# Second cross attention: the softmax row sums come out of the exponentials, their reciprocals are spread and transposed once a batch, and the copies of P stand between the exponentials

## The chip, the cores and the metric

The kernel runs on one core of one Trainium2 chip. Five engines work side by side, each through its own list of instructions in order: PE (TensorE, the matmuls; PEld is its weight loads), ACT (ScalarE), DVE (VectorE), POOL (GpSimd) and SP (SyncE, which issues DMAs). They wait for each other on semaphores. The metric is the device time of one execution in microseconds (us), as a median over runs.

## The reference, cut to what matters

x is 32 batches of 128 tokens with 128 channels; ctx is 32 batches of 77 tokens with 128 channels.

```
x = x + L0_xattn(ctx, layernorm(x))      # first cross attention, 16 heads of 64   (stage a)
x = x + L0_ffn(layernorm(x))             # 8 experts, top 2                        (stage b)
x = x + L1_xattn(layernorm(x), ctx, ctx, mask)   # second cross attention          (stage c)
x = x + L1_ffn(layernorm(x))             # two layers of local attention + FFN     (stages d, f)

def L1_xattn(q, k, v, mask):             # 16 heads of 8 channels
    query, key, value = proj(q, w_q), proj(k, w_k), proj(v, w_v)
    scores = query @ key^T / sqrt(8), masked            # 128 x 77 for each head
    attn = softmax(scores)                              # over the 77 keys
    return (attn @ value, heads side by side) @ w_o.T
```

## The kernel before, in words

The stages a, b, c, d, f run one after the other with a small overlap at the seams. The change is in stage c. There the 32 batches run as a software pipeline: in step i every engine handles several batches at different ages, and `it.b(lag)` is the batch that is `lag` steps old. Each engine's order within a step is written out by hand in `c_tensor`, `c_scalar`, `c_vector` and `c_pool`, and the only links between engines are semaphores. Four PSUM slots of two banks each, R[0] to R[3], are shared by everything: scores of heads 0 to 7 lie in R[2] (half a), those of heads 8 to 15 in R[3] (half b), the transposed P of either half goes through R[1], and R[0] holds the projections, the output of the attention and small transposes.

For one batch the work goes like this, with the lines in question:

- Lag 1 and 2: VectorE adds the two gathered expert answers to X (`X<-c_yg`, L1439), takes the layernorm's statistics and writes the normalized tokens `ac_xn` (L744). TensorE transposes them (L1372) and VectorE copies them out as `c_xT` (L1478).
- Lag 3: TensorE projects query, key and value into R[0] (L1344 to L1346). ScalarE copies them out (`c_qTh`, `c_kh`, `c_vz`, L1400 to L1404; the last of them signals `ac_v`). VectorE makes the low halves and the key blocks from that (`c_qTl`, L1452, to `c_kbl`, L1461, which signals `c_sp`).
- Lag 4: TensorE adds the mask and the scores into R[2] and R[3] (L1328, L1333). VectorE takes the negative maximum over the keys for 8 heads at a time (`largest`, `c_nm`, L1420). ScalarE then takes the exponential of 8 heads, one instruction for each head (`exponentials`, `c_p`, L734), first half a, after the evacuations of lag 3 half b.
- Lag 5: TensorE transposes P, 8 heads at a time, into R[1] (L1314), and ScalarE copies each half out as `c_pT` (L1390); the second half can be transposed only when the copy of the first has emptied R[1]. TensorE then multiplies P with the values (L1360) and P with a matrix of ones `onesz` (L1365), which gives the row sums already spread over the 8 channels of each head and transposed. VectorE takes the reciprocal of the sums (`c_rcT`, 128x128, L1473), multiplies (`c_oT`, L1475).
- Lag 6: TensorE applies the output projection (L1376), and VectorE adds to X (L1480) and takes the statistics for the next stage.

In a step ScalarE's order is: copy of P half a, copy of P half b, exponentials half a, evacuations of lag 3, exponentials half b. VectorE's order is: `ac_xn`, maximum a, maximum b, the expert sum and statistics, the low halves and key blocks, then (behind one wait for L1376, which is the last matmul of TensorE's step) `c_rcT`, `c_oT`, `c_xT`, the addition to X and its statistics.

`exponentials` is a helper which all attention stages call; `warm` is a 128x2 scratch tile on which an activation is run only to have the function's table loaded.

Of the kernel before, what the change touches and what calls it, by code (L numbers as in the profile page):

```python
# [13 lines left out]
ACT = mybir.ActivationFunctionType  # L14
AX = mybir.AxisListType

NB = 32
T = 128
D = 128
SK = 77  # L20
# [3 lines left out]
H1, DH1 = 16, 8  # L24
# [83 lines left out]
def count(b, j=1, k=1, base=0):  # L108

    return (b + base) * k + j  # L110


def program(nc, out, x_in, ctx_in, mask_in, wq0_in, wkv0_in, wo0_in, nrm0_in, wg_in, w1e_in, w3e_in, w2e_in,
            l1_in, wqkv_in, qks_in, wol_in, lng_in, w1l_in, b1l_in, w2l_in,
            ident_in, band_in, rot_in, keyi_in, head_in):
    with ExitStack() as ctx:
# [7 lines left out]
        def at(name, shape, dt=F32):  # L124
            size = 2 if dt == BF16 else 4
            for n in shape[1:]:
                size *= n
            t = nc.alloc_sbuf_tensor_at(name, shape, dt, offset=room[0])
            room[0] += (size + 31) // 32 * 32
            assert room[0] <= nc.sbuf_usable_end, name  # L130
            return t


        R = [ctx.enter_context(nc.psum_tensor(f"slot{i}", [128, 2, 512], F32)) for i in range(4)]
# [8 lines left out]
        eps = at("eps", [128, ST, 2])  # L143
        rs = at("rs", [128, NB])
        ident = at("ident", [128, 128])
# [2 lines left out]
        bandb = at("bandb", [128, 4, 128], BF16)  # L148
        mask = at("mask", [128, SK], I32)
        maskb = at("maskb", [128, 4, SK], BF16)  # L150
        onesz = at("onesz", [128, 4, 4, DH1])
        nhalf = at("nhalf", [128, 32])
        warm = at("warm", [128, 2])
        head = at("head", [128, 4])
# [92 lines left out]
        a = {}  # L247
# [26 lines left out]
        c_ = {}  # L274
# [9 lines left out]
        c_["vz"] = at("c_vz", [128, 4, 4, 4 * 40])  # L284
        c_["nm"] = at("c_nm", [128, 16])
        c_["p"] = at("c_p", [128, 2, 16, SK])
        c_["rcT"] = at("c_rcT", [128, 128])
        c_["pT"] = at("c_pT", [128, 16, 128])
        c_["oT"] = at("c_oT", [128, 2, 128])
# [46 lines left out]
        def S(name):  # L336
            if name not in made:
                made[name] = sem(name)
            return made[name]
# [57 lines left out]
        def split_dve(e):  # L397

            e.memset(zero[:], 0.0).then_inc(S("zeros"), 1)
            e.memset(eps[:, :, 0:1], 0.0).then_inc(S("eps"), 1)  # L400
            e.memset(eps[:, :, 1:2], LN_EPS).then_inc(S("eps"), 1)
            e.memset(nhalf[:], -0.5).then_inc(S("eps"), 1)
            e.wait_ge(S("eps"), 3)
            e.memset(onesz[:], 0.0).then_inc(S("const"), 1)
            e.memset(a["kb"][:], 0.0).then_inc(S("const"), 1)
            for n, ((hi, lo), w) in enumerate(((wq0, 1024), (wkv0, 512))):
                e.wait_ge(S("high"), n + 1)
                e.tensor_tensor(lo[:], stage[:, n, 0:w], hi[:].bitcast(F32), ALU.subtract).then_inc(S("split"), 1)
            e.memset(r_["Ms"][:], 0.0).then_inc(S("r_Ms"), 4)
            first_stats(e, 0)  # L410
            e.wait_ge(S("const_in"), 16 * N_CONST)
            e.tensor_scalar(maskb[:], mask[:].unsqueeze(1).to_broadcast([128, 4, SK]), 0.0, BAND, ALU.is_equal, ALU.mult)\
                .then_inc(S("const"), 1)
            e.tensor_tensor(a["wqk"][:], nrm0[:, 0:1], nrm0[:, 1:2], ALU.mult).then_inc(S("const"), 1)
            e.wait_ge(S("const"), 4)
            for j in range(4):
                e.memset(onesz[:, j, j, :], 1.0).then_inc(S("c_const"), 1)

        def first_stats(e, n):

# [49 lines left out]
        def a_tensor(e):  # L470

            e.wait_ge(S("split"), 2)
            e.wait_ge(S("const"), 4)
            e.wait_ge(S("counted"), 9)

            def router(it):
# [250 lines left out]
                    e.activation(r_["dn"][:], r_["dl"][:], ACT.Exp).then_inc(S("r_ex"), 1)  # L727
            return tiles

        def exponentials(e, t, slot, half, nbank, nk, done, scale=None, head=lambda h: h):  # L730

            for k in range(2 * nbank):
                h = 2 * nbank * half + k
                i = e.activation(t["p"][:, h, :], R[slot][:, k // nbank, nk * (k % nbank):nk * (k % nbank) + nk], ACT.Exp,  # L734
                                 bias=t["nm"][:, h:h + 1], scale=1.0 if scale is None else scale[:, head(h):head(h) + 1])
            i.then_inc(done, 1)

        def normalize(e, t, h, nk):
# [552 lines left out]
        def c_tensor(e):  # L1291
            t = c_

            def body(it):
                if it.static and it.i == 2:
                    e.wait_ge(S("b_xl"), LAST + 1)
                    e.wait_ge(S("c_const"), 5)
                if it.static and it.i == 4:
                    e.wait_ge(S("b_gT"), LAST + 1)
                    e.wait_ge(S("b_ye"), LAST + 1)  # L1300
# [2 lines left out]
                for half, slot in ((0, 2), (1, 3)):  # L1303
                    b = it.b(5)
                    if b is not None:
# [7 lines left out]
                        for k in range(8):  # L1313
                            mm = e.transpose(R[1][0:SK, k // 4, 128 * (k % 4):128 * (k % 4) + 128],  # L1314
                                             t["p"][:, it.m(5, 2), 8 * half + k, :], ident[:])
                        mm.then_inc(S(("ac_PTa", "ac_PTb")[half]), 1)
                    b = it.b(4)
                    if b is not None:
# [18 lines left out]
                b = it.b(3)  # L1337
# [17 lines left out]
                if b is not None:  # L1355
                    e.wait_ge(S("ac_pTb"), count(b, base=NB))
                    for j in range(4):
                        for g in range(4):

                            mm = e.matmul(R[0][32 * g:32 * g + 32, 1, 0:128],  # L1360
                                          t["vz"][0:SK, it.m(5, 4), g, 32 * j:32 * j + 32], t["pT"][0:SK, 4 * g + j, :],
                                          start=(j == 0), stop=(j == 3))
                    for j in range(4):
                        for g in range(4):
                            mm = e.matmul(R[0][32 * g:32 * g + 32, 1, 384:512],  # L1365
                                          onesz[0:SK, j, :, :].rearrange("p a b -> p (a b)"), t["pT"][0:SK, 4 * g + j, :],
                                          start=(j == 0), stop=(j == 3))
                    mm.then_inc(S("ac_PV"), 1)
                b = it.b(2)
                if b is not None:  # L1370
                    e.wait_ge(S("ac_xn"), count(b, base=NB))
# [8 lines left out]
        def c_scalar(e):  # L1380
            t = c_

            def body(it):
                if it.static and it.i == 3:
                    e.wait_ge(S("c_const"), 5)
                b = it.b(5)
                if b is not None:
                    for half in range(2):
                        e.wait_ge(S(("ac_PTa", "ac_PTb")[half]), count(b, base=NB))
                        e.activation(t["pT"][0:SK, 8 * half:8 * half + 8, :].rearrange("p (a c) t -> p a (c t)", a=2),  # L1390
                                     R[1][0:SK, :, :], ACT.Copy).then_inc(S(("ac_pTa", "ac_pTb")[half]), 1)
                b = it.b(4)
                if b is not None:
                    p = {"p": t["p"][:, it.m(4, 2), :, :], "nm": t["nm"]}
                    e.wait_ge(S("ac_mxa"), count(b, base=NB))
                    exponentials(e, p, 2, 0, 4, SK, S("ac_expa"))
                b = it.b(3)
                if b is not None:
                    e.wait_ge(S("c_proj"), count(b))
                    e.activation(t["qT"][0][:, it.m(3, 2), :], R[0][:, 0, 0:128], ACT.Copy, scale=float(DH1) ** -0.5)  # L1400
                    e.activation(t["kh"][:], R[0][:, 0, 128:128 + SK], ACT.Copy)

                    vz = t["vz"][0:SK, it.m(3, 4), :, :].rearrange("p g (j k) -> p g j k", k=32 + DH1)[:, :, :, 0:DH1]
                    e.activation(vz, R[0][0:SK, 0, 256:384].rearrange("p (g j k) -> p g j k", g=4, k=DH1), ACT.Copy)\  # L1404
                        .then_inc(S("ac_v"), 1)
                b = it.b(4)
                if b is not None:
                    e.wait_ge(S("ac_mxb"), count(b, base=NB))
                    exponentials(e, p, 3, 1, 4, SK, S("ac_expb"))
            return body  # L1410

        def c_vector(e):
            t = c_
            e.wait_ge(S("r_w"), 11)

            def largest(b, half, slot):

                s = R[slot][:, :, 0:4 * SK].rearrange("p a (j k) -> p a j k", k=SK)
                e.wait_ge(S(("ac_Sa", "ac_Sb")[half]), count(b, base=NB))
                e.tensor_reduce(t["nm"][:, 8 * half:8 * half + 8], s, AX.X, ALU.max, negate=True)\  # L1420
                    .then_inc(S(("ac_mxa", "ac_mxb")[half]), 1)

            def body(it):
                b = it.b(2)
                if b is not None:
# [2 lines left out]
                b = it.b(4)  # L1428
                if b is not None:
                    largest(b, 0, 2)  # L1430
                    largest(b, 1, 3)
                b = it.b(1)
                if b is not None:
# [36 lines left out]
                    e.wait_ge(S("ac_PV"), count(b3, base=NB))  # L1470
                if b3 is not None:
                    e.wait_ge(S("ac_PV"), count(b3, base=NB))
                    e.reciprocal(t["rcT"][:], R[0][:, 1, 384:512]).then_inc(S("c_rcT"), 1)  # L1473
                    e.wait_ge(S("c_rcT"), count(b3))
                    e.tensor_tensor(t["oT"][:, it.m(5, 2), :], R[0][:, 1, 0:128], t["rcT"][:], ALU.mult).then_inc(S("ac_oTe"), 1)  # L1475
                if b0 is not None:
# [682 lines left out]
```

## Time and profile before

| | |
|---|---|
| median of 3 runs | 1619.96 us (1618.81 to 1622.97) |
| the profiled execution's own time | 1626.23 us |
| its span, first to last instruction | 1624.0 us |
| stage c, about | 610 to 870 us of the span |
| PE, DVE, ACT, POOL busy, share of the span | 91%, 76%, 69%, 56% |
| mean granted TensorE clock | 0.971 |

Busy shares are averages over stages with different limits, so a step of stage c has to be read by itself. In the rows below an entry gives the start in us, the duration, the engine, the line, and the tiles (written from read), with the number of like instructions merged into it; a bracket at the end gives the idle time before it and what ended that.

### The profile page before, as it was taken

How to read it: one execution, taken by the hardware profiler on the slowest of the kernel's cores; microseconds unless marked ns; L12 is line 12 of the kernel's file. 1: busy time of each engine (PE TensorE's matmuls, PEld its weight loads, DVE VectorE, ACT ScalarE, POOL GpSimd, SP SyncE). 2: the span in 40 equal slices, each digit the busy share in tenths (PEclk: the TensorE clock that was granted, in tenths of full speed). 3: DMA queues.
4: the chain of work that ended last, by engine and by line, in shares of the span. 5: the costliest groups of instructions: out<-in, count | busy, mean ns of one | idle time of the engine just before them, and what ended most of it. 6: DMA issues, size and time to landing. Idle time of an engine off the chain costs nothing.

```text
span 1624.0 us, 38573 instructions
## 1 busy us (share of the span) xinstructions
PE 1474.6 (91%) x12380; PEld 1219.6 (75%) x12443; DVE 1228.1 (76%) x3032; ACT 1122.2 (69%) x2666; POOL 913.9 (56%) x789
## 2 busy tenths in 40 slices
PE   4899999899888998999996899999898899999988
PEld 3677777677766876777774788888776788888866
DVE  6888888888856557888874788888666687877765
ACT  4887788688754556888782687877723678788732
POOL 4667778777842104555423677777501777777500
PEclk8999999999999997999995999999999999999999
DMA  9800000000012322100000000000000000000000
GB/s 380 323 2 7 11 10 10 10 17 11 11 53 75 86 73 63 37 18 18 18 8 7 12 15 15 14 15 15 10 11 5 4 17 14 15 15 14 11 23 35
DMA packets 75553, 61.29 MB, mean 38 GB/s; under 512 B 40256, under 2 KB 61120, under 8 KB 74688
## 3 DMA queue, kind: packets, MB, share of 16 engines
q1 hardware_dynamic: 71360, 51.69, 9.9%
q0 software_dynamic: 4096, 8.40, 1.7%
q8 instruction: 50, 0.82, 0.2%
q14 instruction: 47, 0.39, 0.1%
HBM read 21.30 MB, written 30.41 MB: 32 GB/s over the span
## 4 chain that ended last, share of the span: by engine, by line
PE 50%; DVE 31%; ACT 8%; issue 6%; POOL 4%; DMA 1%; DVEq 1%; SPq 0%; POOLq 0%; ACTq 0%
PE slot L1635 6%; PE slot L459 5%; PE slot L461 4%; PE slot L460 4%; PE slot L1618 4%; PE slot L1579 4%; PE slot L1653 3%; PE slot L1588 3%; ACT a_p L734 3%; DVE a_sum L851 3%; POOL a_rq L1097 3%; PE slot L1888 2%; DVE c_nm L1420 2%; DVE a_ssq L959 2%; PE slot L1629 2%
## 5 line engine op out<-in xcount | busy, mean ns | idle before, releaser
L1036 POOL TENSOR_TENSOR rs<-mv,nhalf 128x1 f32 (+1 forms) x160 | 99.9, 624 | 240.4 <-DVE mv L1031 173.3
L1804 POOL TENSOR_TENSOR d_A<-d_A,d_B 128x1024 f32<-128x1024 f32 x64 | 150.8, 2356 | 134.7 <-DVE d_B L1742 134.7
L1808 POOL TENSOR_TENSOR d_r<-d_vv,nhalf 128x16 f32<-128x16 f32 x64 | 186.5, 2914 | 48.4 <-DVE d_vv L1764 48.0
L734 ACT ACTIVATE d_p<-slot,d_nm,d_r 128x128 f32<-128x128 f32 x512 | 186.0, 469 | 27.9 <-DVE d_nm L1755 27.9
L734 ACT ACTIVATE a_p<-slot,a_nm,a_rq 128x77 f32<-128x77 f32 x512 | 163.9, 433 | 54.8 <-DVE a_nm L759 54.8
L734 ACT ACTIVATE c_p<-slot,c_nm 128x77 f32<-128x77 f32 x512 | 118.0, 363 | 8.5 <-DVE c_nm L1420 8.4
L1635 PE MATMUL slot<-d_v,d_pT 128*128 128x65 f32 x1024 | 121.8, 272 | 1.7 <-ACT d_pT L1672 1.7
L1635 PEld LDWEIGHTS slot<-d_v,d_pT 128*128 128x128 f32 x1024 | 119.4, 192 | 2.4 <-ACT d_pT L1672 2.1
L741 POOL TENSOR_TENSOR a_p<-a_p,a_rc 128x616 f32<-128x616 f32 x64 | 80.1, 1251 | 72.1 <-DVE a_rc L853 71.7
L1723 DVE TENSOR_TENSOR d_A<-slot,T 128x1024 f32<-128x1024 f32 x64 | 78.3, 1224 | 47.5 <-PE slot L1579 47.2
L1751 DVE TENSOR_REDUCE slot<-slot 128x8 f32<-128x1024 f32 x64 | 78.9, 1232 | 28.9 <-PE slot L1618 26.3
L1097 POOL TENSOR_TENSOR a_rq<-a_vvq,nhalf 128x16 f32<-128x16 f32 x32 | 95.0, 2968 | 1.8 <-DVE a_vvq L966 1.8
L1390 ACT ACTIVATE c_pT<-slot 77x1024 f32<-77x1024 f32 x64 | 67.0, 1047 | 41.6 <-PE slot L1314 41.6
L1683 ACT ACTIVATE d_oT<-slot 128x512 f32<-128x512 f32 x64 | 38.2, 597 | 78.8 <-PE slot L1629 78.8
L613 PE MATMUL slot<-a_kb,a_qT 128*128 128x154 f32 x512 | 81.4, 303 | 8.3 <-DVE a_pT L894 7.2
L1916 ACT ACTIVATE f_gl<-slot,b1l 128x512 f32<-128x512 f32 (+1 forms) x48 | 32.9, 684 | 77.4 <-PE slot L461 77.4
L1518 POOL DMA_INDIRECT c_yg<-answers,c_gi x64 | 64.3, 1005 | 36.7 <-POOL c_gi L1514 26.3
L1052 POOL DMA_INDIRECT routed<-r_xn,r_ps x64 | 65.0, 1016 | 34.0 <-issue 21.7
L1579 PE MATMUL slot<-ident,d_A 128*128 128x128 f32 x512 | 72.9, 288 | 11.6 <-ACT d_p L734 11.6
L1618 PEld LDWEIGHTS slot<-d_qT 64*128 64x128 f32 x1024 | 62.2, 187 | 27.5 <-issue 27.5
L1664 ACT ACTIVATE d_qT<-slot 128x1024 f32<-128x1024 f32 x64 | 65.7, 1027 | 24.4 <-PE slot L1579 24.4
L613 PEld LDWEIGHTS slot<-a_kb,a_qT 128*128 128x128 f32 x512 | 70.5, 192 | 16.0 <-DVE a_pT L894 14.0
(288 smaller groups left out, 4565.1 us busy)
## 6 DMA issues: line engine op xcount, KB each, us to landing
routed<-zero SPq DMA_DIRECT2D x2, 9216.0 KB, 49.2
b_x<-routed SPq DMA_DIRECT2D x80, 64.0 KB, 1.8
answers<-b_y SPq DMA_DIRECT2D x40, 128.0 KB, 1.9
X<-in_x SPq DMA_DIRECT2D x2, 1024.0 KB, 7.4
d_zx<-Z SPq DMA_DIRECT2D x64, 32.0 KB
H<-Z SPq DMA_DIRECT2D x64, 32.0 KB
out<-f_o SPq DMA_DIRECT2D x8, 256.0 KB, 2.0
d_zx<-Z SPq DMA_DIRECT2D x64, 31.8 KB
```

The source lines that it names most:

```text
L459: e.matmul(o, ws[1], xs[0], start=True, stop=False)
L613: mm = e.matmul(R[slot][:, k // 2, 2 * SK * (k % 2):2 * SK * (k % 2) + 2 * SK], a["qT"][:, c, :], a["kb"][:, it.m(2, 2), c // 2, :], start ...
L734: i = e.activation(t["p"][:, h, :], R[slot][:, k // nbank, nk * (k % nbank):nk * (k % nbank) + nk], ACT.Exp, bias=t["nm"][:, h:h + 1], sca ...
L741: return e.tensor_tensor(p, p, t["rc"][:, h].unsqueeze(2).to_broadcast([128, h.stop - h.start, nk]), ALU.mult)
L1036: return e.tensor_tensor(rs[:, bass.ds(b, 1)], mv[:, bass.ds(b, 1), 1:2].rearrange("p a b -> p (a b)"), nhalf[:, 0:1], ALU.pow)
L1097: e.tensor_tensor(a["rq"][:, it.m(1, 2), :], a["vvq"][:], nhalf[:, 0:16], ALU.pow).then_inc(S("a_rq"), 1)
L1579: mm = e.transpose(R[2][:, c // 4, 128 * (c % 4):128 * (c % 4) + 128], t["A"][:, it.m(4, 2), 128 * c:128 * c + 128], ident[:])
L1618: mm = e.matmul(R[2][:, h % 2, 128 * (h // 2):128 * (h // 2) + 128], t["qT"][o:o + DL, h // 2, :], t["qT"][o:o + DL, 4 + h // 2, :], start ...
L1635: mm = e.matmul(R[3][:, h // 4, 65 * (h % 4):65 * (h % 4) + 65], t["pT"][:, 4 * (h % 2) + h // 2, :], t["v1"][:, it.m(5, 4), h, :], start= ...
L1751: e.tensor_reduce(R[1][:, 0, 0:8], R[2][:].rearrange("p a (j k) -> p a j k", k=128), AX.X, ALU.max, negate=True)\
L1804: e.tensor_tensor(t["A"][:, p, :], t["A"][:, p, :], t["B"][:, p, :], ALU.add).then_inc(S("d_key"), 1)
L1808: e.tensor_tensor(t["r"][:, it.m(2, 4), :], t["vv"][:, p, :], nhalf[:, 0:16], ALU.pow).then_inc(S("d_key"), 1)
```

## The change

The row sums are no longer made by TensorE. Each exponential of stage c gets an `accum_out`, so that ScalarE writes the sum of its 77 results into one column of `c_sum`. In the next step VectorE (`shares`, between maximum a and maximum b) takes the reciprocal of the 16 sums (128x16) and copies it to `c_rx`, each value 8 times (128x128). TensorE transposes that once (128x128), in the place of the 32 matmul instructions with `onesz`. VectorE then copies the transposed reciprocals out of PSUM, where it took the 128x128 reciprocal before. In ScalarE's step the order becomes: copy of P half a, exponentials a, copy of P half b, evacuations of lag 3, exponentials b. The matrix `onesz` and its memsets at the start go, and an exponential on `warm` is put at the start of step 3.

```diff
-        onesz = at("onesz", [128, 4, 4, DH1])
+        c_["sum"] = at("c_sum", [128, 2, 16])
+        c_["rc"] = at("c_rc", [128, 16])
+        c_["rx"] = at("c_rx", [128, 16, DH1])
...
-        def exponentials(e, t, slot, half, nbank, nk, done, scale=None, head=lambda h: h):
+        def exponentials(e, t, slot, half, nbank, nk, done, scale=None, head=lambda h: h, total=None):
...
-                                 bias=t["nm"][:, h:h + 1], scale=1.0 if scale is None else scale[:, head(h):head(h) + 1])
+                                 bias=t["nm"][:, h:h + 1], scale=1.0 if scale is None else scale[:, head(h):head(h) + 1],
+                                 accum_out=None if total is None else total[:, h:h + 1])
...  c_tensor
-                    for j in range(4):
-                        for g in range(4):
-                            mm = e.matmul(R[0][32 * g:32 * g + 32, 1, 384:512],
-                                          onesz[0:SK, j, :, :].rearrange("p a b -> p (a b)"), t["pT"][0:SK, 4 * g + j, :],
-                                          start=(j == 0), stop=(j == 3))
-                    mm.then_inc(S("ac_PV"), 1)
+                    e.wait_ge(S("c_rx"), count(b))
+                    e.transpose(R[0][:, 1, 384:512], t["rx"][:].rearrange("p a b -> p (a b)"), ident[:]).then_inc(S("ac_PV"), 1)
...  c_scalar
+                if it.static and it.i == 3:
+                    e.activation(warm[:], eps[:, 0, :], ACT.Exp)
+                b4, b5 = it.b(4), it.b(5)
+                for half in range(2):
+                    if b5 is not None:
+                        e.wait_ge(S(("ac_PTa", "ac_PTb")[half]), count(b5, base=NB))
                         e.activation(t["pT"][0:SK, 8 * half:8 * half + 8, :].rearrange("p (a c) t -> p a (c t)", a=2),
                                      R[1][0:SK, :, :], ACT.Copy).then_inc(S(("ac_pTa", "ac_pTb")[half]), 1)
+                    if half == 0 and b4 is not None:
+                        p = {"p": t["p"][:, it.m(4, 2), :, :], "nm": t["nm"]}
+                        total = t["sum"][:, it.m(4, 2), :]
+                        e.wait_ge(S("ac_mxa"), count(b4, base=NB))
+                        exponentials(e, p, 2, 0, 4, SK, S("ac_expa"), total=total)
...
-                    exponentials(e, p, 3, 1, 4, SK, S("ac_expb"))
+                    exponentials(e, p, 3, 1, 4, SK, S("ac_expb"), total=total)
...  c_vector
+            def shares(b, m):
+                e.wait_ge(S("ac_expa"), count(b, base=NB))
+                e.wait_ge(S("ac_expb"), count(b, base=NB))
+                e.reciprocal(t["rc"][:], t["sum"][:, m, :]).then_inc(S("c_rc"), 1)
+                e.wait_ge(S("c_rc"), count(b))
+                e.tensor_copy(t["rx"][:], t["rc"][:].unsqueeze(2).to_broadcast([128, 16, DH1])).then_inc(S("c_rx"), 1)
...
                     largest(b, 0, 2)
+                b = it.b(5)
+                if b is not None:
+                    shares(b, it.m(5, 2))
+                b = it.b(4)
+                if b is not None:
                     largest(b, 1, 3)
...
-                    e.reciprocal(t["rcT"][:], R[0][:, 1, 384:512]).then_inc(S("c_rcT"), 1)
+                    e.tensor_copy(t["rcT"][:], R[0][:, 1, 384:512]).then_inc(S("c_rcT"), 1)
```

## Rows read from the trace of the kernel before

**Rows 1.** The page: busy us and share of the span, by engine.
```profile
PE 1474.6 (91%) x12380; PEld 1219.6 (75%) x12443; DVE 1228.1 (76%) x3032; ACT 1122.2 (69%) x2666; POOL 913.9 (56%) x789
```

**Rows 2.** Chain of waits, 737 to 753 us: shares of the stretch by line.
```profile
by line: DVE c_nm L1420 22.1%; issue 16.3%; DVE c_rcT L1473 11.0%; DVE X L1439 7.9%; DVE c_kbl L1461 5.9%; DVE st L1484 5.7%; DVE ac_xn L744 5.4%; DVE st L1443 3.8%; DVE c_oT L1475 3.6%; DVE c_qTl L1452 3.6%; DVE agg L1029 3.6%; DVE X L1480
```

**Rows 3.** Timeline of one step, 738 to 747 us (start, us, engine, line, instruction).
```profile
738.72 1.50 DVE L1420 TENSOR_REDUCE c_nm<-slot 128x8 f32<-128x616 f32 x2
...
739.55 1.84 ACT L734 ACTIVATE c_p<-slot,c_nm 128x77 f32<-128x77 f32 x8 [0.20 <-DVE c_nm L1420]
...
739.88 1.08 PE L1360 MATMUL slot<-c_pT,c_vz 77*32 77x128 f32 x32
...
740.78 1.06 PE L1365 MATMUL slot<-c_pT,onesz 77*32 77x128 f32 x32
...
741.23 0.33 ACT L1400 ACTIVATE c_qTh<-slot 128x128 fp32r<-128x128 f32 x1
...
741.77 0.33 PE L1372 MATMUL slot<-ident,ac_xn 128*128 128x128 f32 x1
...
741.85 0.29 DVE L1452 SCALAR_TENSOR_TENSOR c_qTl<-slot,c_qTh 128x128 fp32r<-128x128 f32 x1
741.93 0.39 PE L1376 MATMUL slot<-l,c_oT 128*128 128x128 f32 x2
...
742.97 0.95 DVE L1473 RECIPROCAL c_rcT<-slot 128x128 f32<-128x128 f32 x1
...
745.62 1.02 ACT L1390 ACTIVATE c_pT<-slot 77x1024 f32<-77x1024 f32 x1 [1.19 <-PE slot L1314]
...
745.79 1.50 DVE L1420 TENSOR_REDUCE c_nm<-slot 128x8 f32<-128x616 f32 x2
```

**Rows 4.** Timeline of a step in the second half of the stage.
```profile
782.82 1.50 DVE L1420 TENSOR_REDUCE c_nm<-slot 128x8 f32<-128x616 f32 x2
...
787.21 0.94 DVE L1473 RECIPROCAL c_rcT<-slot 128x128 f32<-128x128 f32 x1
...
790.27 1.50 DVE L1420 TENSOR_REDUCE c_nm<-slot 128x8 f32<-128x616 f32 x2
```

**Rows 5.** Groups of VectorE instructions, whole span: count, busy us, mean ns.
```profile
L1473 DVE RECIPROCAL c_rcT<-slot 128x128 f32<-128x128 f32 x32 | 30.4, 949 | 15.0 <-PE slot L1376 15.0
...
L853 DVE RECIPROCAL a_rc<-a_sum 128x8 f32<-128x8 f32 x64 | 13.0, 203 | 2.2
...
L1478 DVE COPY c_xT<-slot 128x128 f32<-128x128 f32 x32 | 8.9, 280 | 0.0
...
L988 DVE RECIPROCAL r_w<-r_w 128x32 f32<-128x32 f32 x1 | 0.4, 353 | 0.0
```

**Rows 6.** ScalarE's timeline, 1175 us: its smallest instruction and the next.
```profile
1175.80 0.20 ACT L1699 ACTIVATE warm<-eps 128x2 f32<-128x2 f32 x1
1175.91 1.01 ACT L1672 ACTIVATE d_pT<-slot 128x1024 f32<-128x1024 f32 x1
```

**Rows 7.** Groups of ScalarE instructions, 637 to 853 us: the exponentials.
```profile
L734 ACT ACTIVATE c_p<-slot,c_nm 128x77 f32<-128x77 f32 x471 | 108.7, 364 | 5.5 <-DVE c_nm L1420 5.4
```

**Rows 8.** ScalarE's timeline where stage c begins.
```profile
613.50 0.28 ACT L1400 ACTIVATE c_qTh<-slot 128x128 fp32r<-128x128 f32 x1 [4.20 <-PE slot L1346]
...
614.16 1.28 ACT L734 ACT_TABLE_LOAD   x1
618.45 1.84 ACT L734 ACTIVATE c_p<-slot,c_nm 128x77 f32<-128x77 f32 x8 [3.00 <-DVE c_nm L1420]
```

**Rows 9.** VectorE's timeline: the maximum of batch 2, half a.
```profile
633.63 0.79 DVE L1420 TENSOR_REDUCE c_nm<-slot 128x8 f32<-128x616 f32 x1
```

**Rows 10.** Timeline of the stage's last exponentials: the maximum of batch 31 first.
```profile
848.64 0.79 DVE L1420 TENSOR_REDUCE c_nm<-slot 128x8 f32<-128x616 f32 x1
...
848.98 1.02 ACT L1390 ACTIVATE c_pT<-slot 77x1024 f32<-77x1024 f32 x1 [1.19 <-PE slot L1314]
...
849.90 3.50 ACT L734 ACTIVATE c_p<-slot,c_nm 128x77 f32<-128x77 f32 x16
850.14 1.08 PE L1360 MATMUL slot<-c_pT,c_vz 77*32 77x128 f32 x32 [0.32 <-ACT c_pT L1390]
```

**Rows 11.** Chain of waits, 752 to 900 us: a piece of the last batch.
```profile
871.63 1.71 PE slot L1365 x32
```

**Rows 12.** Stretches: PE, PEld, DVE, ACT, POOL busy us, granted clock, DMA share, GB/s.
```profile
614.00:617.00 3.00, 1.17 (x6) 0.71 (x8) 1.96 (x9) 1.42 (x2) 1.99 (x5) 0.50 0.95 390
...
640.00:740.00 100.00, 93.06 (x1391) 75.42 (x1395) 89.27 (x259) 81.46 (x281) 52.09 (x81) 1.00 0.09 25
```

More of the change, by code:

```diff
@@ L403, in split_dve @@
             e.wait_ge(S("eps"), 3)
-            e.memset(onesz[:], 0.0).then_inc(S("const"), 1)
             e.memset(a["kb"][:], 0.0).then_inc(S("const"), 1)
@@ L414, in split_dve @@
             e.tensor_tensor(a["wqk"][:], nrm0[:, 0:1], nrm0[:, 1:2], ALU.mult).then_inc(S("const"), 1)
-            e.wait_ge(S("const"), 4)
-            for j in range(4):
-                e.memset(onesz[:, j, j, :], 1.0).then_inc(S("c_const"), 1)
         def first_stats(e, n):
@@ L472, in a_tensor @@
             e.wait_ge(S("split"), 2)
-            e.wait_ge(S("const"), 4)
+            e.wait_ge(S("const"), 3)
             e.wait_ge(S("counted"), 9)
@@ L1296, in body @@
                     e.wait_ge(S("b_xl"), LAST + 1)
-                    e.wait_ge(S("c_const"), 5)
+                    e.wait_ge(S("c_const"), 1)
                 if it.static and it.i == 4:
@@ L1362, in body @@
                                           start=(j == 0), stop=(j == 3))
-                    for j in range(4):
-                        for g in range(4):
-                            mm = e.matmul(R[0][32 * g:32 * g + 32, 1, 384:512],
-                                          onesz[0:SK, j, :, :].rearrange("p a b -> p (a b)"), t["pT"][0:SK, 4 * g + j, :],
-                                          start=(j == 0), stop=(j == 3))
-                    mm.then_inc(S("ac_PV"), 1)
+                    e.wait_ge(S("c_rx"), count(b))
+                    e.transpose(R[0][:, 1, 384:512], t["rx"][:].rearrange("p a b -> p (a b)"), ident[:]).then_inc(S("ac_PV"), 1)
                 b = it.b(2)
@@ L1384, in body @@
                 if it.static and it.i == 3:
[L1385 to L1389, printed above, removed]
+                    e.wait_ge(S("c_const"), 1)
+                if it.static and it.i == 3:
[4 more added lines that the diff above has]
+                        e.wait_ge(S(("ac_PTa", "ac_PTb")[half]), count(b5, base=NB))
                         e.activation(t["pT"][0:SK, 8 * half:8 * half + 8, :].rearrange("p (a c) t -> p a (c t)", a=2),
                                      R[1][0:SK, :, :], ACT.Copy).then_inc(S(("ac_pTa", "ac_pTb")[half]), 1)
[L1392 to L1396, printed above, removed]
+                    if half == 0 and b4 is not None:
[3 more added lines that the diff above has]
+                        exponentials(e, p, 2, 0, 4, SK, S("ac_expa"), total=total)
                 b = it.b(3)
```

## The prediction

> **What bounds the kernel now.** I read the page first. TensorE looks like the bound with 91% of the span [rows 1], but that is a mean over stages with different limits, so I went to stage c, where the change is. The chain of waits there runs through VectorE: nearly all lines of that stretch are VectorE's, with the maximum `c_nm` ahead (22.1%) and the reciprocal `c_rcT` next (11.0%) [rows 2]. Then I read one step in the timeline. It lasts 745.79 - 738.72 = 7.07 us from maximum to maximum [rows 3], and in the second half of the stage 790.27 - 782.82 = 7.45 us [rows 4], on average 7.26. The stage has 29 such intervals, from the maximum of batch 2 at 633.63 to that of batch 31 at 848.64, 215.0 us in all [rows 9, 10]. What a step gains or loses counts 29 times.
>
> The reader is to see in the step who waits for whom. ScalarE stands idle once, 1.19 us in front of the second copy of P, so its own work is 7.07 - 1.19 = 5.88 us. VectorE goes from instruction to instruction. The two meet at one place: the maximum a ends at 738.72 + 0.79 = 739.51, ScalarE starts the exponentials at 739.55, evacuates from 741.23, and VectorE's `c_qTl`, which needs the evacuations, starts at 741.85 [rows 3, 9]. In the same 2.3 us VectorE has done maximum b and the expert sum. So today the trip maximum, exponentials, evacuation, VectorE is just hidden behind VectorE's own list. Whatever lengthens it shows in every step.
>
> **The change, part by part.** *The new order on ScalarE* puts the second copy of P between exponentials a and the evacuations. That removes the idle 1.19 us, which was not the bound, and lengthens the trip, which is. The trip is now, without any price for the sums: 0.04 us from the maximum's end to the exponentials; 741.23 - 739.55 = 1.68 for the eight; 1.02 for the copy [rows 3]. From the copy's end to P times V are 850.14 - 850.00 = 0.14 us [rows 10]. From there 740.78 - 739.88 = 0.90 until the next group can start; that is now the one transpose of `c_rx`, which I price as the transpose of `ac_xn`, 741.93 - 741.77 = 0.16 to its follower, so 0.16 twice and 0.39 for the output projection [rows 3]. VectorE's last list begins only behind that projection, 0.04 later. Together 1.79 from the copy's end.
>
> *On VectorE* this last list starts with a copy instead of the reciprocal: 949 ns become 280, the price of `c_xT`, which has the same shape and also comes out of PSUM [rows 5]: 0.67 less. From its start to the end of the next maximum it was 745.79 + 0.79 - 742.97 = 3.61 us [rows 3, 9], so now 2.94; in the second half 790.27 + 0.79 - 787.21 = 3.85, so 3.18 [rows 4]. The closed trip is 0.04 + 1.68 + 1.02 + 1.79 + 2.94 = 7.47 us against 7.07, and 7.71 against 7.45: on average +0.33 a step. The path over the evacuations is about 0.15 shorter and hides behind this one.
>
> *The two new VectorE instructions* cost 0.25 (a 128x16 reciprocal, between 203 ns for 128x8 and 353 for 128x32 [rows 5]), a wait of some 0.03 on its own result, and 0.28 for the spread copy, as `c_xT`: 0.56 against the 0.67 that go, so VectorE's own list stays at about 7 us. I cost them at nothing, because VectorE now has idle time while ScalarE does the copy: if that cover goes, they are those 0.56 us. They wait for exponentials b of the step before, which end before ScalarE's first copy of this step; queued behind them are maximum b and the expert sum, both needed well after. The transpose's wait for `c_rx` is over 4 us early.
>
> *TensorE* loses 32 instructions a batch, some 0.83 us (741.77 - 740.78 less 0.16 [rows 3]); that is in the 1.79 above.
>
> *The sums* (`accum_out`) are the open price. No instruction of this trace writes one. Call it x for each exponential: 8x lies on the trip, 16x on ScalarE's own list. Below, x is 0. The nearest rows are ScalarE's smallest instruction, 128x2: it lasts 0.20 us and lets its follower start after 0.11 [rows 6]. If the sum is written by an instruction of its own, x is 0.11 where it overlaps so, and 0.20 where it doesn't. Worse, exponentials now overlap: one lasts 0.364 us [rows 7], but eight take 1.68, 0.21 each. A read that starts only once the exponential is over would cost 0.364 + 0.11 - 0.21 = 0.264, and with its full duration 0.354. I take x = 0.155, the middle of 0.11 and 0.20, because a scalar for each partition is nearest to the 128x2 row.
>
> The Trainium skill, in "VectorE: DVE Perf Modes", section "Two Vector instructions with no wait between them", says that on VectorE an operation that also writes out its accumulator is two instructions, the main one and a read; no row here shows whether ScalarE does likewise, but if so, it speaks against this change, which has 512 of them. "ScalarE: Activation LUTs", section "What ACT_TABLE_LOAD costs", has 186 ns plus 0.833 ns per element for an ACTIVATE with immediate operands, of which some 93 ns overlap with a neighbour; the 0.20 us of [rows 6] agree. By these figures, as an estimate, x would be 0.093 and the sum +31 us instead of the one below.
>
> *The rest* is free. The table load moves from 614.16 into the 4.20 us that ScalarE idles before 613.50; today it hides in the 3.00 us before 618.45 [rows 8]. If that cover were gone it would be 1.28 us, once. The memsets at the start are off the path. At the end of the stage the copy of batch 30 now waits for exponentials a of batch 31: it ends at 849.43 + 0.04 + 1.68 + 8x + 1.02 = 853.4 instead of 850.0, 3.4 us later [rows 10]; against that stand the matmuls with ones of the last two batches, 0.83 and, at half speed, 1.71 - 0.32 = 1.4 [rows 11], and two reciprocals, 1.34. Net -0.2: nothing.
>
> **The sum.** A step grows by 0.33 + 8 x 0.155 = 1.57 us, to 8.83 on average; ScalarE's own list, 5.88 + 16 x 0.155 = 8.36, stays below. 29 x 1.57 = +46 us: the profiled execution's 1626.2 us become 1672. That execution lies 6.3 us above the median of the runs, 1619.96, to which I add the same: 1666 us. The two ends of the likely x give +35 (0.11) and +56 (0.20).
>
> **The rivals.** *The sums are dear, and ScalarE becomes the bound.* From x = 0.214 on, where 7.59 + 8x = 5.88 + 16x, its own list decides. With 0.264 a step is 10.1 us, +2.84, +82: 1702 us; with 0.354 +124: 1744. For it speaks that nothing shows a read can overlap the exponential whose sum it reads; against it, that all neighbours on ScalarE overlap.
>
> *The sums are free.* Then only the longer trip is left, +10 less 1 at the stage's end: 1629 us. Nothing in the trace excludes it.
>
> *Faster: VectorE stays the bound and gets shorter.* With x = 0, VectorE's list loses up to 0.67 - 0.20 - 0.03 - 0.20 = 0.24 us where the new instructions overlap their neighbours; 29 steps give -7, the end of the stage -1: 1612 us. It decides only if the trip of 7.47 us is shorter than VectorE's 6.83, so 0.64 of it would have to be a wait that isn't there. The place to look is the 1.79 behind the copy, which I took from neighbours' starts.
>
> *TensorE's clock falls.* In 640 to 740 us it is granted in full (1.00, the 2.4 GHz level) at 93% busy; after a thin stretch it was 0.50 (1.2 GHz) at 614 to 617, with 1.17 of 3 us busy [rows 12]. The new step has 0.83 us less TensorE work and is longer: 0.93 x 7.41 - 0.83 = 6.1 of 7.41 + 1.57 = 8.98, 68% busy. If that drops the clock, the 0.90 + 0.71 us of TensorE on the trip double: +46 more, 1712 us. "TensorE: Matmul & The Clock Gate" of the Trainium skill, section "Part 1: The HAM clock gate (the "warmup" mystery)", has the slow clock as the default that activity lifts; the two rows agree.
>
> **How the numbers follow.** Chances: forecast 50%, dear sums 21%, free sums 15%, faster 9%, clock 5%. The range 1627 to 1702 us takes in the free case and the forecast, and the dear one up to 0.264; outside are the faster case, the dearer third of the dear one (7%) and nearly all of the clock's, about 2 in 10. A measurement of this kernel tells a difference of about 0.3%, 5 us, from none. Faster than that: 8%, the ninth hundredth of that case falling within. Within: that one and a third of the free case, 6%. Slower: 86%.
>
> **What would show it.** Right: ScalarE has extra entries or a wider spacing between exponentials (0.21 now), by 0.11 to 0.20 us; its 1.19 us stall before the second copy is gone; VectorE idles behind L1376 or the evacuations once a step; the steps last 8.4 to 9.2 us. Dear: ScalarE has no gap in a step. Free: spacing 0.21 still, steps of 7.6. Wrong altogether: VectorE without a gap in steps under 7, or a granted clock of 0.5 within the stage. The first thing that would make it wrong is x; the second is an evacuation or a projection that starts earlier than the row it was priced by.

## The result, and the profile after

The changed kernel takes 1688.17 us in the median of 8 runs (1684.82 to 1689.66), the kernel before 1620.66 beside it (8 runs): a ratio of 1.0415, 95% interval 1.040 to 1.043, or +67.5 us. The forecast was +46. The profiled execution has a span of 1684.3 us, 60.3 more than before.

The page after, busy us and share of the span by engine, and ScalarE's groups between 640 and 900 us, which answer to [rows 1] and [rows 7]:

```profile
PE 1498.1 (89%) x11388; PEld 1234.4 (73%) x11451; DVE 1226.5 (73%) x3091; ACT 1166.7 (69%) x3179; POOL 910.7 (54%) x789
```

```profile
L732 ACT ACTIVATE c_p<-slot,c_nm 128x77 f32<-128x77 f32 x428 | 132.2, 349 | 34.1 <-DVE c_nm L1417 34.1
L732 ACT ACTIVATION_READ_ACCUMULATOR c_p<-slot,c_nm 128x1 f32 x429 | 99.3, 231 | 0.0
```

TensorE has 992 recorded instructions less, and yet more busy time: its instructions got slower. ScalarE has 513 more, 512 of them a new kind, the read of the accumulator, one behind each exponential. And ScalarE now waits 34.1 us for the maximum, where it waited 5.4.

One step of the new order in the timeline, at 763 to 770 us, against [rows 3]:

```profile
763.47 0.80 DVE L1417 TENSOR_REDUCE c_nm<-slot 128x8 f32<-128x616 f32 x1 [0.89 <-PE slot L1332]
...
764.30 0.33 ACT L732 ACTIVATE c_p<-slot,c_nm 128x77 f32<-128x77 f32 x1 [1.23 <-DVE c_nm L1417]
...
764.52 0.19 ACT L732 ACTIVATION_READ_ACCUMULATOR c_p<-slot,c_nm 128x1 f32 x1
764.62 0.32 ACT L732 ACTIVATE c_p<-slot,c_nm 128x77 f32<-128x77 f32 x1
...
766.72 1.03 ACT L1387 ACTIVATE c_pT<-slot 77x1024 f32<-77x1024 f32 x1
...
767.89 1.08 PE L1359 MATMUL slot<-c_pT,c_vz 77*32 77x128 f32 x32 [1.77 <-ACT c_pT L1387]
...
769.18 0.39 PE L1371 MATMUL slot<-l,c_oT 128*128 128x128 f32 x2
...
769.60 0.29 DVE L1482 COPY c_rcT<-slot 128x128 f32<-128x128 f32 x1
```

The reader is to see the trip as it was laid out: maximum, exponentials a, second copy, P times V, projection, VectorE. The eight exponentials now take 766.72 - 764.30 = 2.42 us where they took 1.68 [rows 3]: x, the price of one sum, is 0.74 / 8 = 0.0925 us. ScalarE's 1.19 us stall before the second copy is gone in such a step, but ScalarE stands 1.23 us in front of the exponentials instead, and TensorE 1.77 us in one piece in front of P times V.

What I had given 5% is in the stretches (columns as in [rows 12]): the granted clock fell within the stage.

```profile
640.00:740.00 100.00, 84.42 (x742) 66.96 (x742) 67.22 (x215) 77.06 (x381) 38.99 (x60) 0.74 0.07 21
740.00:840.00 100.00, 81.90 (x774) 64.69 (x773) 68.28 (x223) 76.41 (x381) 38.84 (x63) 0.82 0.05 14
```

A mean of 0.74 and 0.82 is a mixture of the two levels, 1.2 and 2.4 GHz; [rows 12] had 1.00 in the same first stretch. The lengths of the steps show both. From maximum a to maximum a of the next batch, on VectorE's timeline:

```profile
654.30 0.80 DVE L1417 TENSOR_REDUCE c_nm<-slot 128x8 f32<-128x616 f32 x1 [0.80 <-PE slot L1332]
...
662.59 0.79 DVE L1417 TENSOR_REDUCE c_nm<-slot 128x8 f32<-128x616 f32 x1
```

That step, at the full clock, has 8.29 us. The chain of waits through it is the trip as it was laid out, through VectorE's last list to the next maximum (start, us, what):

```profile
654.30 0.81 DVE c_nm L1417
...
655.14 2.56 ACT c_p L732 x16
657.70 0.89 ACT c_pT L1387
...
658.72 1.08 PE slot L1359 x32
...
660.43 0.30 DVE c_rcT L1482
...
662.33 0.34 DVE ac_xn L743
```

As stretches, that step, the one in front of it and the one behind it (columns as in [rows 12]):

```profile
643.41:654.30 10.89, 10.89 (x75) 8.66 (x76) 6.25 (x21) 7.44 (x37) 3.69 (x6) 0.52 0.05 13
654.30:662.59 8.29, 6.25 (x76) 4.97 (x77) 6.28 (x21) 7.22 (x37) 3.00 (x4) 1.00 0.06 18
662.59:672.08 9.49, 7.62 (x74) 6.14 (x73) 6.38 (x22) 7.20 (x37) 3.94 (x7) 0.82 0.05 14
```

In the step granted 0.52 TensorE is recorded busy from end to end. At the slow level the chain of waits goes another way round, here at 701 to 711 us (start, us, what):

```profile
702.34 0.81 DVE c_nm L1417
...
703.18 2.56 ACT c_p L732 x16
705.74 0.89 ACT c_pT L1387
...
706.76 1.08 PE slot L1359 x32
...
708.44 1.54 PE slot L1313 x8
709.97 0.52 PE slot L1327 x2
710.49 1.07 PE slot L1332 x4
```

From the copy on everything is TensorE's: P times V, then, without VectorE in between, the next batch's transposes of P (1.54 us for eight, 1.1 at the full clock), mask and scores, which VectorE's maximum waits for. Over the whole stage the 29 intervals, from batch 2 to batch 31, have (914.06 - 634.12) / 29 = 9.65 us on average, 2.24 more than before:

```profile
634.12 0.80 DVE L1417 TENSOR_REDUCE c_nm<-slot 128x8 f32<-128x616 f32 x1 [1.35 <-PE slot L1332]
...
914.06 0.80 DVE L1417 TENSOR_REDUCE c_nm<-slot 128x8 f32<-128x616 f32 x1 [1.07 <-PE slot L1332]
```

That is +64.9 us, more than the 60.3 of the span: behind the maximum of batch 31 lie 770.2 us, before 775.4. Plain steps at the full clock are 1.06 to 1.23 us longer than before (8.29 for 7.06, 8.46 for 7.40); 29 times that would be 31 to 36 us. As an estimate from these rows, about 30 us of the 64.9 lie in the steps of a lower granted clock.

### The profile page after: what moved, and what is told of

Read it like the earlier page. It is cut to its first block, busy times and chain, and to the rows that moved or that the text cites. A ratio compares the mean times of both kernels' runs of the same rounds, so it can differ in the third digit from the quotient of the medians.

```text
span 1684.3 us, 37196 instructions
## 1 busy us (share of the span) xinstructions
PE 1498.1 (89%) x11388; PEld 1234.4 (73%) x11451; DVE 1226.5 (73%) x3091; ACT 1166.7 (69%) x3179; POOL 910.7 (54%) x789
## 4 chain that ended last, share of the span: by engine, by line
PE 56%; DVE 22%; ACT 13%; issue 5%; POOL 4%; DMA 1%; DVEq 0%; SPq 0%; POOLq 0%; ACTq 0%
PE slot L1644 6%; PE slot L457 5%; ACT c_p L732 4%; PE slot L459 4%; PE slot L458 4%; PE slot L1627 4%; PE slot L1588 4%; PE slot L1662 3%; PE slot L1597 3%; ACT a_p L732 3%; PE slot L1313 3%; DVE a_sum L850 3%; POOL a_rq L1096 3%; PE slot L1359 2%; PE slot L1897 2%
## 5 line engine op out<-in xcount | busy, mean ns | idle before, releaser
L1035 POOL TENSOR_TENSOR rs<-mv,nhalf 128x1 f32 (+1 forms) x160 | 92.3, 577 | 308.6 <-DVE mv L1030 196.0
L732 ACT ACTIVATE c_p<-slot,c_nm 128x77 f32<-128x77 f32 x512 | 158.1, 349 | 42.1 <-DVE c_nm L1417 42.1
L732 ACT ACTIVATION_READ_ACCUMULATOR c_p<-slot,c_nm 128x1 f32 x512 | 118.2, 231 | 0.0
L1313 PE MATMUL slot<-ident,c_p 128*77 128x128 f32 x512 | 94.2, 345 | 7.8 <-ACT c_pT L1387 7.3
L1313 PEld LDWEIGHTS slot<-ident,c_p 128*77 128x77 f32 x512 | 80.2, 194 | 16.6 <-ACT c_pT L1387 12.8
L1417 DVE TENSOR_REDUCE c_nm<-slot 128x8 f32<-128x616 f32 x64 | 51.1, 798 | 48.3 <-PE slot L1332 48.2
L1359 PE MATMUL slot<-c_pT,c_vz 77*32 77x128 f32 x1024 | 44.5, 327 | 46.9 <-ACT c_pT L1387 46.9
```

Source lines behind the costliest of these rows:

```text
L1035: return e.tensor_tensor(rs[:, bass.ds(b, 1)], mv[:, bass.ds(b, 1), 1:2].rearrange("p a b -> p (a b)"), nhalf[:, 0:1], ALU.pow)
```

## The experiments

All times are medians, beside runs of the kernel before on the same chip (1619.9 to 1621.2).

**The changed kernel with more work on TensorE.** The theory: sums of 0.0925 us, a longer trip, and the clock. If the clock is a cause, work for work's sake in TensorE's idle gap has to make the kernel faster.

```diff
@@ c_tensor, in front of the wait for ac_pTb
+                if not it.static:
+                    for _ in range(12):
+                        e.transpose(R[0][:, 1, 384:512], ident[:], ident[:])
```

> The changed kernel with 12 more transposes of the identity on TensorE in each looped step, in the gap in front of P times V, into a PSUM area that is overwritten right after. Theory (the sums cost 0.093 us each on the trip, and the rest of the loss is TensorE's slow clock): the added work keeps the clock at 1.00 in the stage, the steps fall to 8.2 to 8.5 us, and the time to about 1652 us although TensorE does more. Rival (the clock is a symptom, the steps are long for another reason): the granted clock may rise, but the time stays at 1688 us or grows by the added work, up to 12 x 0.11 x 29 = +38.

Measured: 1661.49 us, ratio 1.0253 (1.0234 to 1.0271). That is 27 us faster than the changed kernel, with 12 transposes a step more to do. The stretches of that run:

```profile
640.00:740.00 100.00, 88.66 (x970) 71.94 (x971) 73.75 (x239) 84.13 (x421) 43.63 (x68) 0.93 0.08 23
740.00:840.00 100.00, 88.40 (x998) 71.89 (x996) 75.89 (x249) 86.09 (x437) 43.20 (x70) 1.00 0.06 16
```

The clock is back, nearly throughout, and the steps have the length of the trip: the maximum of one batch starts at 699.10, of the next at 707.30, 8.20 us. The rival fell. The time lies 9 us over the 1652 expected. The added transposes stand in the looped steps alone, and in unrolled steps at the stage's two ends the clock still falls. The last interval without them at the start, and the first with them:

```profile
644.84:655.81 10.97, 10.97 (x75) 8.75 (x76) 6.25 (x21) 7.46 (x37) 3.69 (x6) 0.52 0.05 13
655.81:664.02 8.21, 7.46 (x87) 6.07 (x88) 6.29 (x21) 7.24 (x37) 3.01 (x4) 1.00 0.07 18
```

The last three intervals have 9.51, 9.16 and 10.89 us at granted clocks of 0.82, 0.84 and 0.51. The kernel before has 7.15 us in the first of these four places and 7.11, 6.97 and 6.63 in the others; what they grew beyond the other steps is nearly all of the 9 us.

**The changed kernel without the sums**, first as it is, then with 8 transposes of the identity a step as above.

```diff
-                        exponentials(e, p, 2, 0, 4, SK, S("ac_expa"), total=total)
+                        exponentials(e, p, 2, 0, 4, SK, S("ac_expa"))
...
-                    exponentials(e, p, 3, 1, 4, SK, S("ac_expb"), total=total)
+                    exponentials(e, p, 3, 1, 4, SK, S("ac_expb"))
... c_vector, once
+                if it.static and it.i == 3:
+                    e.memset(t["sum"][:], 1.0).then_inc(S("c_fill"), 1)
```

> The changed kernel without accum_out: the sums are set to 1.0 once, so the output isn't normalized; all else stays. Theory (8 sums of 0.093 us on the trip, and the clock): steps of 7.5 to 7.7 us where the clock is full, 1630 us; TensorE's busy share is about 80%, so if the clock still falls in places, up to 1650. Rival (the sums are nearly all of the loss, the order none): 1615 to 1621 us. Rival (the order and the clock are nearly all): 1670 or more.

> The changed kernel without accum_out (the sums are set to 1.0 once, the output isn't normalized) and with 8 transposes of the identity a looped step on TensorE in front of P times V, overwritten right after. Theory (what is left of the loss without the sums is the longer trip, and the rest was the clock): the clock stays at 1.00, steps of 7.5 to 7.7 us, +10: 1630 us. Rival (the clock is no cause): 1647 us as without the added work, or more.

Measured: 1647.03 us, ratio 1.0184 (1.0155 to 1.0214), and 1630.63 us, ratio 1.0054 (1.0033 to 1.0075). With the clock held up (0.98 and 1.00 in the two stretches of 100 us) and no sums, what remains is the longer trip, and it costs the 10 us that it was worked out to; a step goes from 683.16 to 690.63, 7.47 us, and in the second half of the stage steps last 7.71, both as worked out:

```profile
683.16 0.79 DVE L1420 TENSOR_REDUCE c_nm<-slot 128x8 f32<-128x616 f32 x1
...
690.63 0.79 DVE L1420 TENSOR_REDUCE c_nm<-slot 128x8 f32<-128x616 f32 x1
```

So the four numbers stand in a row: before 1621; longer trip 1631; with the sums 1661, some 9 us of slow clock at the stage's ends among them; with the clock as it falls by itself 1688.

**The new order alone, in the kernel before.** The same hunk of `c_scalar` as in the change, without `total`.

> The kernel before with ScalarE's new order alone; no sums by ScalarE, the matmuls with ones and the reciprocal stay. Theory (the trip decides): from the second copy of P to the end of the next maximum now lie P times V, the ones, the projection and VectorE's last list, 0.04 + 1.68 + 1.02 + 2.62 + 3.61 = 8.97 us a step, +53 at a full clock, 1673 us, more with a slower clock. Rival (removing ScalarE's stall helps or is neutral): 1620 us or less.

Measured: 1711.46 us, ratio 1.0569 (1.0552 to 1.0587), the slowest of all. A step at the full clock:

```profile
665.29 0.79 DVE L1419 TENSOR_REDUCE c_nm<-slot 128x8 f32<-128x616 f32 x1
...
674.27 0.79 DVE L1419 TENSOR_REDUCE c_nm<-slot 128x8 f32<-128x616 f32 x1
```

8.98 us, where the trip was added up to 8.97. The rest over 1673 is the clock again (0.77 and 0.83 in the two stretches): most of the longer steps, of 11 us and more, were granted 0.56 to 0.71. So the clock falls with all of TensorE's work, too. The stall that the order removes was worth nothing by itself; the trip that it lengthens was worth all.

**The changed kernel with ScalarE's old order, and the kernel before with sums that nobody reads.**

```diff
@@ c_scalar of the changed kernel: both copies of P first, then
+                    total = t["sum"][:, it.m(4, 2), :]
+                    e.wait_ge(S("ac_mxa"), count(b, base=NB))
+                    exponentials(e, p, 2, 0, 4, SK, S("ac_expa"), total=total)
```

> The changed kernel with ScalarE's old order (both copies of P, then exponentials a); all else stays. Theory: ScalarE's list with its stall is 7.06 + 16 x 0.093 = 8.54 us a step, +37 over before at a full clock, 1658 us; with the stall at the slow clock (the 1.1 us transposes become 1.9) 9.4 us, 1683. Rival (the new order is what costs): 1640 us or less. Rival (the new order gains 1.19 us a step, as the stall it removes): 1688 + 29 x 1.19 = 1722.

> The kernel before, whose exponentials in the second cross attention also write their sums, which nobody reads; order, ones and reciprocal stay as they were. Theory: ScalarE's list with its stall, 7.06 us, grows by 16 x 0.093 to 8.54 us a step, +37: 1657 us where the clock stays full; TensorE has all its work, so the clock falls less than in the changed kernel. Rival (the sums cost what lies on the trip alone, 8 of 16): +0.74 a step less what VectorE's list hides, 1641 us.

Measured: 1671.14 us, ratio 1.0307 (1.0277 to 1.0337), and 1685.43, ratio 1.0418 (1.0389 to 1.0447). Steps at the full clock have 668.84 - 660.33 = 8.51 us in the first and 677.55 - 669.13 = 8.42 in the second, for 8.54 worked out: with the old order ScalarE's own list with its stall decides, and all 16 sums count. So with the sums the new order is the shorter one at the full clock (8.2 to 8.3), and yet the old order is 17 us faster in all, though its clock falls too (0.81 and 0.78). In the step at the full clock it leaves TensorE 1.02 us in one gap for 1.77; that this is the reason is argued, not shown. The second kernel, with all of TensorE's work, I had expected at 1657. The clock fell there too (0.89 and 0.82 in the two stretches): eight of the 29 steps were granted less than 0.9 and lasted 8.9 to 12.1 us, by an estimate from their lengths some 18 us more than if they had grown like the others. That is most of the 21 us by which the profiled execution, 1677.8, lies over 1657; the median lies 28 over it. So the sums alone cost 65 us in the old kernel, nearly as much as the whole change.

**The clock without a longer step.** The kernel before without the matmuls with ones.

```diff
-                    for j in range(4):
-                        for g in range(4):
-                            mm = e.matmul(R[0][32 * g:32 * g + 32, 1, 384:512],
-                                          onesz[0:SK, j, :, :].rearrange("p a b -> p (a b)"), t["pT"][0:SK, 4 * g + j, :],
-                                          start=(j == 0), stop=(j == 3))
...  c_vector
-                    e.reciprocal(t["rcT"][:], R[0][:, 1, 384:512]).then_inc(S("c_rcT"), 1)
+                    e.reciprocal(t["rcT"][:], R[0][:, 1, 0:128]).then_inc(S("c_rcT"), 1)
```

> The kernel before without the matmuls with ones; the reciprocal reads the product of P and V instead, so the output isn't the attention's. TensorE loses 0.83 us a step and nothing gets longer. Theory A (the lost work alone drops the clock): granted clock below 1.00 between 640 and 840 us, steps over 7.5, 1630 us or more. Theory B (the clock falls because steps are longer and TensorE stands idle in one piece in front of P times V): clock 1.00, steps as before, 1614 to 1620 us.

Measured: 1623.70 us, ratio 1.0025 (1.0008 to 1.0042). Neither theory as put:

```profile
640.00:740.00 100.00, 89.54 (x916) 68.98 (x914) 81.84 (x235) 75.20 (x263) 48.10 (x75) 0.85 0.09 24
740.00:840.00 100.00, 86.61 (x955) 65.46 (x952) 84.49 (x249) 77.52 (x276) 47.97 (x77) 0.95 0.07 17
```

The lost work alone lowers the granted clock: over the whole span it is 0.963 to 0.973 in the ten executions of this kernel, 0.973 to 0.981 in the sixteen of the kernel before. But it falls in three spells only. Plain steps outside the spells keep their 7.05 us, in the second half of the stage 7.4; four at the slow level last 8.54, 8.73, 10.84 and 9.13. One of either kind:

```profile
654.02:661.08 7.06, 6.25 (x76) 4.76 (x75) 6.33 (x21) 5.87 (x22) 3.62 (x6) 1.00 0.08 22
...
718.66:729.50 10.84, 10.84 (x74) 8.54 (x75) 6.50 (x19) 5.98 (x21) 3.73 (x7) 0.51 0.05 12
```

In the slow one TensorE's own work fills the step. So the slow clock costs time here too, 11.8 us between the maxima of batches 2 and 31 in the profiled execution, which lies 4.7 us above the median. In the changed kernel the clock falls far more often. Less work, longer steps and one idle piece come together in the changed kernel, and no run separates what each of them does to the clock.

**What held the step of 7.07 us before.** Three kernels: a copy for the reciprocal (`e.tensor_copy` for `e.reciprocal` on `c_rcT`), each copy of P cut in two by PSUM bank, and both.

```diff
@@ c_scalar, for each half; c_tensor waits for a bank at a time
-                        e.activation(t["pT"][0:SK, 8 * half:8 * half + 8, :].rearrange("p (a c) t -> p a (c t)", a=2),
-                                     R[1][0:SK, :, :], ACT.Copy).then_inc(S(("ac_pTa", "ac_pTb")[half]), 1)
+                        for q in range(2):
...
+                            e.activation(t["pT"][0:SK, 8 * half + 4 * q:8 * half + 4 * q + 4, :].rearrange("p c t -> p (c t)"),
+                                         R[1][0:SK, q, :], ACT.Copy).then_inc(S("c_q" if q == 0 else ("ac_pTa", "ac_pTb")[half]), 1)
```

> The kernel before with a plain copy in place of the 128x128 reciprocal, so the output is multiplied by the sums instead of divided. Theory 1 (VectorE's list is the one bound of the kernel before): 0.67 us a step less, 29 x 0.67 = 19, 1601 us. Theory 2 (ScalarE's list with its 1.19 us stall, 5.88 + 1.19 = 7.06 us, is a bound of the same length): nothing in the steps of 7.07, at most 0.4 us in those of 7.45, so 1614 to 1620 us.

> The kernel before with each copy of P cut in two, one PSUM bank each, so that the transposes of half b start when the first bank is empty. ScalarE's stall shrinks from 1.19 us to about 0.1, its list with the rest of the stall to some 6.2 us. Theory (VectorE's list and ScalarE's list with its stall are two bounds of 7.07 us): VectorE's list holds the steps at 7.07, so 1610 to 1620 us. Rival (the stall is the one bound): steps of 6.3, 1595 us or less.

> The kernel before with the cut copies of P and with the plain copy in place of the 128x128 reciprocal (the output is multiplied by the sums instead of divided). Either edit alone left the steps at 7.06 to 7.12 us. Theory (two bounds of the same length, VectorE's list and ScalarE's list with its stall): together they shorten the steps to VectorE's 6.4 us or a little more, 29 x 0.6 = 17 less, 1603 us. Rival (a third bound at 7.06, TensorE's list for one, holds the steps): 1612 us or more.

Measured: 1614.42 us, ratio 0.9970 (0.9952 to 0.9987); 1617.09, ratio 0.9975 (0.9964 to 0.9986); 1602.25, ratio 0.9880 (0.9863 to 0.9898). With the copy, 0.67 us off VectorE's list, a step still has 653.23 - 646.14 = 7.09 us, and ScalarE's stall stands as it was; some steps fall to 6.4 to 6.9, and the mean of the 29 is 7.24 us for 7.41. With the cut copies plain steps at the full clock keep 7.07 us, and 7.4 in the second half of the stage (two steps at the slow level, in which none of TensorE's work is missing, last 9.5). The stall is down to 0.31, but now ScalarE waits for VectorE:

```profile
657.98 1.16 ACT L1397 ACTIVATE c_pT<-slot 77x512 f32<-77x512 f32 x2
659.45 1.08 ACT L1397 ACTIVATE c_pT<-slot 77x512 f32<-77x512 f32 x2 [0.31 <-PE slot L1315]
661.27 0.97 ACT L734 ACTIVATE c_p<-slot,c_nm 128x77 f32<-128x77 f32 x4 [0.74 <-DVE c_nm L1427]
```

Only with both do the plain steps fall throughout, to 655.01 - 648.23 = 6.78 us, on average 6.95 with those that also split weights. The kernel before had two bounds of one length. The 6.4 us of VectorE's list was reached in a few steps only; TensorE is now recorded busy for 98% and 99% of the two stretches of 100 us, so a third bound may be near, which no run tests. The cut copies change nothing in what is computed, and are the fastest such kernel here, by a quarter of a per cent.

**A second attempt at that: the cut copies, and `c_kbh` on GpSimd.**

```diff
@@ c_pool, in front of the root of lag 1 (c_vector no longer has it, c_tensor waits for c_kbh)
...
+                    e.wait_ge(S("ac_v"), count(b, base=NB))
+                    e.tensor_tensor(c_["kb"][0][:, it.m(3, 2), :, :], c_["kh"][:].bitcast(F32).unsqueeze(1).to_broadcast([128, 4, SK]),
+                                    head[:].unsqueeze(2).to_broadcast([128, 4, SK]), ALU.mult).then_inc(S("c_kbh"), 1)
```

> The same with the cut copies, and with the product c_kbh (0.39 us of VectorE's list) computed by GpSimd. Theory (both bounds are now shortened): VectorE's list 6.7 us, 29 x 0.37 = 11: 1609 us, under both kernels. Rival (GpSimd's product comes late for the scores, or a third bound stands right behind): 1615 us or more.

Measured: 1617.88 us, ratio 0.9981 (0.9970 to 0.9993): no better than without it. The product comes late, as the rival said:

```profile
652.61 0.64 DVE L1467 TENSOR_TENSOR c_kbl<-c_kl,head 128x308 fp32r<-128x308 f32 x1
652.83 0.97 POOL L1531 TENSOR_TENSOR c_kbh<-c_kh,head 128x308 fp32r<-128x308 f32 x1
...
653.86 0.44 PE L1332 MATMUL slot<-maskb,identb 128*128 128x308 bf16 x2 [0.38 <-POOL c_kbh L1531]
```

GpSimd is still issuing a gather when the keys are there, takes 0.97 us, and TensorE's scores wait for it.

## Why the prediction was right, and where it was off

The direction was right, and so was its reason: the trip from one maximum to the next. 7.47 and 7.71 us were worked out for it without sums; 7.47 and 7.71 were measured with the clock held up, and the whole term, +10 us, came out as 1630.63 against 1621.22. By the signs that it named the rest came out mixed. The extra entries on ScalarE are there, the stall before the second copy is gone, and VectorE waits behind the evacuations and the output projection. But the spacing of the exponentials grew by 0.09 us where 0.11 to 0.20 was said, and the steps have 8.29 us at the full clock and 9.65 on average, on either side of the 8.4 to 9.2. And a granted clock of about 0.5 within the stage, put down as a sign of being wrong altogether, is there in steps of 10.3 to 11.0 us.

*The sums* are the term that was mis-sized. I took x = 0.155, the middle between a follower's start and a whole duration of the 128x2 instruction [rows 6]; it is 0.0925, the lower end less a little. That the sum is an instruction of its own was right; that it overlaps its exponential fully, I had half discounted. The estimate from the Trainium skill, "ScalarE: Activation LUTs", section "What ACT_TABLE_LOAD costs", was 0.093, and the trace agrees with its 0.0925. The read itself is recorded longer than the small ACTIVATE of that estimate, 231 ns in the mean. With x = 0.0925 the sum gives 7.47 + 0.74 = 8.21 and 7.71 + 0.74 = 8.45 us a step; at the full clock 8.29 was measured and, with the added work, 8.20. That makes 29 x (0.33 + 0.74) = +31, against the +46 forecast.

*The clock* is the step that failed. I argued it at 5%, as a case apart, and it came together with the forecast: 0.74 and 0.82 in the stage, 27 us net by the kernel with more work on TensorE, and some 9 more in the unrolled steps that it leaves without that work. The argument had been right in form (less work, a longer step, one idle piece) and wrong in its weight, because I looked for it at the end of a chain of other cases instead of in the new step itself: the timeline that I had drawn up leaves TensorE idle between projection and P times V, 1.77 us by the trace. "TensorE: Matmul & The Clock Gate", section "Part 1: The HAM clock gate (the "warmup" mystery)", of the Trainium skill, has activity lift a slow default; the runs agree, as the two stretches went from 0.74 and 0.82 to 0.93 and 1.00 with the added transposes. That the forecast came within 22 us of the time is luck in part: the sums were put 15 us too dear, and the clock, left out of the forecast, cost some 30 to 36.

*ScalarE's stall* I called no bound. It was one, of the same length as VectorE's list: 5.88 + 1.19 = 7.07 us, which only the kernel with both edits shortened throughout. The reading of the chain of waits, which named VectorE alone [rows 2], missed it. (From maximum to maximum [rows 3] show a second wait of 0.20 us on ScalarE; from one start of exponentials a to the next, 739.55 to 746.62, there is only the 1.19.) It did no harm to the forecast, since the trip became longer than both. Nor did the average step of 7.26 us, which left out those that also split weights: the 29 intervals of 215.0 us have 7.41.

*VectorE's new instructions* were free as forecast: the 128x16 reciprocal took 0.24 us for 0.25 assumed, the spread copy 0.23 for 0.28, the copy in place of the reciprocal 0.29 for 0.28. *The end of the stage* was put at nothing, and was close to it: from the maximum of batch 31 to the last output projection 26.4 us pass, before 27.2. Most of the 5.1 us by which the span behind that maximum is shorter lies in the stages behind, whose code is the same; the profiled execution of the kernel before lay 5.6 us above the median beside it.

## What to carry to other kernels

Before reordering an engine's list to fill a stall, close the loop: write down which instruction of the next step waits, through all engines, for the one that you move, and add that trip up from the rows; here it came out within 0.1 us, and the order alone, which fills a stall of 1.19 us a step, cost 5.7%, the fall of the clock included. When one engine's list is as long as another's list with its stall, the chain of waits shows only one of the two, and an edit to one alone gains next to nothing. Work taken from TensorE is not free to remove: here the loss of 32 small matmuls a step alone lowered the granted clock to 0.85 in a stretch, and in slow steps TensorE became the bound. Longer steps lowered it too, with all of TensorE's work in place, so look at the granted clock step by step.

## What the runs showed of the hardware

An accumulator output of ScalarE is an ACTIVATION_READ_ACCUMULATOR of 192 to 266 ns behind each instruction, which moves its follower by 0.0925 us. TensorE's granted clock fell from 1.00 to 0.74 in a stretch of 100 us in which TensorE was still busy 84% of the time, and to 0.85 where 32 small matmuls a step were taken out and no step was made longer by it at the full clock; 12 transposes of the identity a step, into a PSUM area that is overwritten right after, brought the 0.74 back to 0.93 and the next stretch to 1.00. Where GpSimd's product of the same shape ran beside it, VectorE's `c_kbl` took 0.61 to 1.00 us (29 times); in the three steps where that product had ended before, it took 0.48, and 0.47 in the kernel before.
